# Zero fills of the sorting buffer planned later, in a kernel whose order comes from a list scheduler

**Profiler page.** The page is one execution under the profiler, slowest core; times in us unless marked ns, Lnnn a source line. Parts: engine busy times, 40 slices in busy tenths (PEclk is TensorE's granted clock), DMA queues, the critical chain, the costliest instruction groups (busy, mean ns, idle before and its releaser), DMA issues.

```text
span 881.2 us, 28093 instructions
## 1 busy us (share of the span) xinstructions
PE 799.9 (91%) x9774; PEld 635.9 (72%) x9774; DVE 638.7 (72%) x2233; ACT 608.5 (69%) x1995; POOL 605.9 (69%) x837
## 2 busy tenths in 40 slices
PE   7898898999897999998889989998888999998997
PEld 4667676677665878876657777876566889887886
DVE  2776767776765788877695787877876976756675
ACT  4993868787776577767668568786688875773332
POOL 6589877777888877778968753359888645347342
PEclk9999999999998999999998999999999999999999
DMA  8934220121242354313113255313151346768786
GB/s 240 268 104 135 76 69 26 50 52 47 63 152 63 108 165 120 105 58 99 33 45 126 78 155 154 108 36 112 45 176 45 104 133 190 225 191 256 241 286 222
DMA packets 73241, 109.34 MB, mean 124 GB/s; under 512 B 9232, under 2 KB 53392, under 8 KB 72976
## 3 DMA queue, kind: packets, MB, share of 16 engines
q1 hardware_dynamic: 69264, 99.68, 37.6%
q0 software_dynamic: 3840, 7.87, 2.9%
HBM read 92.04 MB, written 15.48 MB: 122 GB/s over the span
## 4 chain that ended last, share of the span: by engine, by line
PE 46%; DVE 17%; POOL 15%; issue 9%; ACT 6%; DMA 5%; SPq 1%; POOLq 0%; DVEq 0%; ACTq 0%
PE bank L1267 7%; PE bank L1162 6%; PE bank L1275 6%; PE bank L1155 5%; POOL rows L1079 4%; PE bank L1222 4%; PE bank L1175 3%; PE bank L1131 3%; PE bank L1124 2%; DVE heads L1452 2%; DMA yb<-made,row 2%; DVE P L1429 2%; ACT P L1310 1%; ACT PT L1321 1%; PE bank L1183 1%
## 5 line engine op out<-in xcount | busy, mean ns | idle before, releaser
L1321 ACT COPY PT<-bank 128x512 f32<-128x512 f32 x256 | 150.4, 597 | 16.4 <-PE bank L1162 14.2
L1162 PE MATMUL bank<-cst,P 128*128 128x128 f32 x1024 | 153.4, 280 | 4.1 <-ACT P L1313 1.2
L1310 ACT ACTIVATE P<-P,nmax 128x257 f32<-128x257 f32 x256 | 131.6, 518 | 22.4 <-DVE nmax L1429 21.7
L1313 ACT ACTIVATE P<-bank,nmax 128x257 f32<-128x257 f32 x256 | 124.1, 492 | 30.7 <-DVE nmax L1433 30.0
L1162 PEld LDWEIGHTS bank<-cst,P 128*128 128x128 f32 x1024 | 115.4, 143 | 37.0 <-issue 19.5
L1429 DVE CUSTOM_DVE_ANT_0 P<-bank,maskb 128x257 f32<-128x257 f32 x256 | 111.5, 477 | 17.0 <-PE bank L1155 16.7
L1155 PE MATMUL bank<-KT,spread 32*128 32x257 f32 x1024 | 93.1, 433 | 21.5 <-DVE nmax L1429 3.4
L1433 DVE TENSOR_REDUCE nmax<-bank 128x1 f32<-128x257 f32 x256 | 95.6, 413 | 17.6 <-PE bank L1155 17.4
L1267 PE MATMUL bank<-xgT,blob 128*128 128x128 f32 x704 | 94.1, 280 | 4.9 <-issue 3.3
L1275 PE MATMUL bank<-blob,hT 128*128 128x128 f32 x648 | 89.5, 280 | 4.8 <-DVE hT L1600 4.1
L1267 PEld LDWEIGHTS bank<-xgT,blob 128*128 128x128 f32 x704 | 84.5, 192 | 12.4 <-issue 8.0
(11 more groups left out here) (152 smaller groups left out, 1849.8 us busy)
## 6 DMA issues: line engine op xcount, KB each, us to landing
blob<-blob_in SPq DMA_DIRECT2D x58, 578.0 KB, 5.2
blob<-blob_in SPq DMA_DIRECT2D x46, 384.0 KB, 3.6
ctxT<-ctx_in SPq DMA_DIRECT2D x32, 512.0 KB, 4.0
maskb<-bias SPq DMA_DIRECT2D x52, 129.0 KB, 2.8
xg<-rows SPq DMA_DIRECT2D x88, 64.0 KB, 2.9
made<-yt SPq DMA_DIRECT2D x88, 64.0 KB
bias<-hT SPq DMA_DIRECT2D x13, 129.0 KB, 2.8
hT<-mask_in SPq DMA_DIRECT2D x13, 128.5 KB, 2.2
```

What stands on the lines that cost most here:

```text
L1162: ins = nc.tensor.transpose(ps[:, k * 128:k * 128 + 128], P[s][:, 2 * m + k // 2, (k % 2) * 128:(k % 2) * 128 + 128], ident)
L1310: nc.scalar.activation(P[s][:, m, :], P[s][:, m, :], ACT.Exp, bias=nmax[s][:, m:m + 1], scale=-1.0, accum_out=sums[s][:, m:m + 1]).then_in ...
L1313: nc.scalar.activation(P[s][:, m, :], ps[:, 0:SK], ACT.Exp, bias=nmax[s][:, m:m + 1], accum_out=sums[s][:, m:m + 1]).then_inc(exp_done[s], 1)
L1321: nc.scalar.copy(PT[:, where, m % 2 * 512:m % 2 * 512 + 512], ps[:, :]).then_inc(pt_done[s], 1)
```

**Timings so far.**

| what | value |
|---|---|
| time, median of 3 runs | 890.63 us (886.4 to 894.81) |
| profiled execution | 882.98 us, its span 881.2 us |
| busy: PE, DVE, ACT, POOL | 799.9, 638.7, 608.5, 605.9 us (91, 72, 69, 69% of the span) |
| chain that ended last, by engine | PE 46%, DVE 17%, POOL 15%, issue 9%, ACT 6%, DMA 5%, SP's queue 1% |
| hardware DMA queue | 99.68 MB, 37.6% of 16 engines' span |

**Reference program.**

```python
def reference(x, ctx, mask, ...):
    x = x + L0_xattn(layernorm(x), ctx, ctx, mask, ...)   # masked softmax over 257 keys
    x = x + L0_attn(layernorm(x), ...)                     # causal, with a bias from line coordinates
    x = x + L0_ffn(layernorm(x), ...)                      # 8 experts, top 2, silu
    x = x + L1_xattn(layernorm(x), ctx, ctx, ...)
    x = x + L1_attn(layernorm(x), ...)
    x = x + L1_ffn(layernorm(x), ...)                      # 8 experts, top 2, relu
    return x
```

**Modification.** The fills get a planned start of 110 us.

The earliest planned time of the "zero" steps goes from 22 us to 110 us, and that of SyncE's other steps from 22 to 20 us. Nothing else in the text changes: durations, priorities and the code of the steps stay. The scheduler computes all orders and banks anew from these numbers. The first scatter still waits for the fills.

```diff
-SP_BEGIN = 22.0
+SP_BEGIN = 20.0
+ZERO_FROM = 110.0
...
-        since.append(first[n] if n < len(first) else SP_BEGIN if e == SP else BEGIN)
+        since.append(ZERO_FROM if kind == "zero" else first[n] if n < len(first) else SP_BEGIN if e == SP else BEGIN)
```

**Effect.** The kernel now needs 0.9% more time.

| | before | after |
|---|---|---|
| time, median of 20 runs each | 888.81 us | 894.82 us |
| ratio | | 1.009, 95% interval 1.0067 to 1.0114 |
| span of the profiled execution | 881.2 us | 887.2 us |
| TensorE's mean granted clock in it | 0.992 | 0.986 |

What follows compares the result with a forecast made beforehand. The prediction held that not the fills but busy TensorE and ScalarE bound the kernel where the change acts, with three jobs in flight. It summed 890.6 - 3 + 5 to about 893 us, range 880 to 907.

Steps and rivals of the forecast that it cites:

- 3 us won: Direct sum of TensorE's idle time, earlier constants and less idle time to 120 us, against the later fills: 3 us less.
- Contexts that land earlier find no idle engine: Until 60 us, contexts landing 8 to 12 us earlier win little; TensorE's idle time from 20 to 40 us is 2.15 us.
- The last constants would land perhaps 1 us earlier: At the start, last constants share a full DMA system with the first fill; perhaps 1 us of 8.92 us won.
- Masks staged earlier take GpSimd's load out of the stretch from 80 to 100 us, and idle time shrinks by half: Idle 4.2 us from 80 to 100 us and 1.9 us from 100 to 120 us may shrink by half.
- All later steps are listed anew, and a new order costs some 5 us: All later steps on five engines get a new order under priorities that fitted the old one: plus 5 us.
- The fills hold the queue for 10 to 13 us behind 110 us: about 1 us: SyncE's queue behind 110 us, DMA used at 0.15 and few loads due: the fills cost about 1 us.
- All idle time of TensorE to 140 us goes, 879 us: Faster case: jobs 3 to 8 overlap fully, about 12 us won, new order as good; over 1% faster had chance 0.2.

**Why the prediction was right in its number and wrong in its cause.**

**The main cause.** The kernel became slower, 894.82 us against 888.81 (ratio 1.009), because moving the fills away brought the conversion of the staged masks forward, into a stretch where each load of a mask waits on SyncE's queue for a store issued just before to land (2.4 to 3.8 us each for three in a row), a wait that the plan takes as zero. GpSimd, VectorE and in the end TensorE stand behind it between 44 and 56 us. With five staging tiles in place of three and every order kept, the ratio went from 1.009 to 1.0019 (0.9985 to 1.0054); the same five tiles in the kernel before gave 1.0005.

**Forecast: 893 us, range 880 to 907, slower by over 1% with a chance of 0.33, within 1% with 0.47.** The time of 894.8 us is close to the number, and the ratio of 1.009 falls into the class that was given the highest chance. The closeness is luck. The forecast was 2.4 us more than its base of 890.6, and the measured change is 6.0 us by the medians and 8 by the ratio; part of the gap was hidden by a base that came out 1.8 us lower with 20 runs (888.8). The number was a sum of 3 us won and 5 us lost, and the sizes and the cause of both were off. The 3 us do not follow from their own terms either: 2.15 us of idle TensorE, 1 us for the constants and half of 4.2 + 1.9 us, less 1 us for the fills, are 5.2 us at most, and no reason was given for taking 3.

**"Contexts that land earlier find no idle engine."** This held. The first new context goes out at 18.12 us and not at 34.06, the first keys made from a new context begin at 30.42 us and not at 41.04, and TensorE's busy time from 20 to 40 us rose by 1.4 us only, of the 2.15 us there were.

**"The last constants would land perhaps 1 us earlier."** Right in size: the matmuls that wait for them began at 22.86 us, 0.8 us earlier.

**"Masks staged earlier take GpSimd's load out of the stretch from 80 to 100 us, and idle time shrinks by half."** This is the step that failed. GpSimd's load there did fall, from 18.70 to 14.33 us. TensorE's idle time did not shrink by half: it went from 4.2 to 3.6 us there and from 1.9 to 1.1 us between 100 and 120. But the prediction asked only where the load leaves, and not whether the masks can arrive at the pace of the new place. The steps went ahead of softmax work, and VectorE stood 8.4 us for them between 44 and 56 us, where it had stood 1.5. TensorE's busy time from 40 to 60 us fell from 19.73 to 14.53 us, at a granted clock of 0.85 in place of 1.00. What was booked as a gain of up to 3 us is where the loss comes from.

**"All later steps are listed anew, and a new order costs some 5 us."** Wrong as a mechanism for this change. The scheduler's orders are the same again from 101 us of its plan on, the fills apart, and its planned end is 1.4 us earlier, not later. The delay against the kernel before was 7.3 us at 116 us, read at the load of the same context (that of job 9), and 6.0 us at the end of the profiled executions: nothing was added behind. That the orders met again was not to be taken for granted: with the fills left where they were and only SyncE's other steps moved from 22 to 20 us, the same scheduler plans an end at 863.9 us in place of 836.7 (computed, not run).

**"The fills hold the queue for 10 to 13 us behind 110 us: about 1 us."** They held it for 8.52 us and cost nothing that shows: the delay was 7.28 us before them and 7.35 us behind. Moved to 86 us, where the queue was idle, with all other orders kept, they left the time at a ratio of 1.0107 (1.0072 to 1.0141).

**"All idle time of TensorE to 140 us goes, 879 us": the way to a faster kernel.** It did not come, and not only because of the stall: with five staging tiles, which take most of the stall away, the ratio is 1.0019.

**The clock's part.** TensorE was idle for 3.24 us ahead of 50.65 us, and the granted clock in the stretches behind it, in the changed kernel, was this (us, busy us by engine, clock):

```profile
48.00:50.00 2.00, 0.00 (x0) 0.00 (x0) 0.69 (x3) 0.18 (x1) 1.85 (x2) 1.00 0.76 265
50.00:52.00 2.00, 1.35 (x9) 0.73 (x10) 0.86 (x4) 1.07 (x3) 0.48 (x2) 0.64 0.22 58
52.00:54.00 2.00, 2.00 (x6) 1.07 (x6) 0.00 (x0) 0.00 (x0) 0.98 (x1) 0.50 0.38 121
54.00:56.00 2.00, 1.04 (x5) 0.42 (x4) 1.83 (x9) 0.77 (x3) 2.00 (x3) 1.00 0.40 113
56.00:58.00 2.00, 1.24 (x11) 0.94 (x12) 1.45 (x8) 2.00 (x7) 1.92 (x5) 0.85 0.94 254
58.00:60.00 2.00, 2.00 (x35) 1.50 (x33) 1.44 (x6) 2.00 (x7) 1.92 (x4) 0.50 0.12 34
```

0.50 is the level of 1.2 GHz in place of 2.4. At it the 32 small matmuls of one product with V took 1.94 us at 58.45 us, and 1.08 us at the full clock at 49.77 us in the kernel before. A mean of 0.85 over 20 us takes away at most 3 us of work at the full clock, an estimate from those rows; with five staging tiles the clock stayed at 1.00 in that stretch. TensorE's waits for VectorE between 44 and 64 us were 5.0 us (4.1 and 0.9), where the kernel before had none. So the stall is perhaps half of the loss or more, and the clock up to the other half; the two were not separated, since the clock fell because of the stall. The Trainium skill, page "TensorE: Matmul & The Clock Gate", section "Part 1: The HAM clock gate", says that the clock is halved when TensorE has been idle. The rows agree: 1.00 up to the stall, 0.50 behind it.

**What stays open.** Why the earlier contexts and masks bring no gain once the wait is gone: the plan promised 1.4 us, and the measured 1.0019 (0.9985 to 1.0054) does not show it: a gain of 1.4 us would be a ratio of 0.998, at the lower edge of that interval. One candidate is in the traces: in the three kernels with the changed order, that with five tiles among them, TensorE's mean clock from 80 to 100 us was 0.91, 0.91 and 0.86, and in the two with the order before it was 1.00. With five tiles it fell to 0.50 from 88 to 90 us, behind a stretch (84 to 88 us) in which TensorE was busy 0.74 and 0.87 of 2.00 us. That takes at most 1.8 us of work at the full clock, an estimate from the 0.91; no run shows what it costs. The kernel planned with a lag of 3.1 us behind each mask store, 1.0027 (0.9987 to 1.0068), agrees with its own planned end, 2.5 us later than before. Differences of this size can't be told apart with these runs.

**What to carry to other kernels.**

When work is planned earlier on an in-order engine, look up what has to arrive for it and how fast that chain can go: here a store, its landing, and a load into the same tile, 2.4 to 3.8 us for the landing alone in each of three turns on one queue. The queue's total of such waits says little (23.0 us in the kernel before, harmless; 26.9 us in the changed one, behind a delay of 7 us); what counts is what stands behind the step that waits. A list scheduler with a zero lag between two steps of a DMA queue is right only as long as its orders leave slack there, and comparing planned with seen times at one late step of the first stretch (a slip of 3.7 us against 12.5) finds such a gap at once.

**What was not expected of the hardware.**

A stall of 3.24 us on TensorE was followed by matmuls at a granted clock of 0.50 between 52 and 54 us. From 54 to 56 us the clock was at 1.00, and between 58 and 60 us it was at 0.50 again, with TensorE busy 2.00 of 2.00 us there. No single gap of TensorE ahead of this second fall was longer than 0.9 us: there were two, of 0.88 and 0.84 us, and TensorE was busy only 1.04 and 1.24 of 2.00 us in the two stretches before. So in this trace the clock fell behind two short gaps close together as well as behind one long stall. And four fills of 704 to 768 KB, which held SyncE's queue for 12.93 us at the start of the kernel before and for 8.52 us behind 116 us in the changed one, cost little at either place: TensorE was busy 17.85 us of the 20 beside the first (19.24 without them), the delay did not change across the second, and with the masks' wait taken away the late fills gave a ratio of 1.0019 to the early ones.
